# A graph-attention and expert kernel: the products of a graph in the order T, V, scores, attention, and maxima over partitions by TensorE and VectorE

## What was changed

In a graph, TensorE's order T, scores, V, attention becomes T, V, scores, attention. The first two attention products are built in pieces as the row tiles of the probabilities come. The three kinds of maxima over partitions leave GpSimd: TensorE multiplies the column, broadcast to 128x128, by the identity (`spread`), and VectorE reduces the 128 columns of the result. On GpSimd the rows of the second norm are made ahead of the scatter of the graph before. On ScalarE the next graph's normed tiles (`xn_tiles`) and `gate` stand ahead of the first `relu` of the scores; on VectorE the next graph's statistics and `route` stand ahead of the first masked maximum, and `largest` is read at the start of its own graph. The load of x is queued ahead of that of the adjacency.

```diff
@@ -326,6 +327,7 @@
         YF = [t.rearrange("p a j n -> p (a j n)").bitcast(F32)[:, h * SUB * D:(h + 1) * SUB * D].rearrange(
             "p (s d) -> p s d", s=SUB) for t in (XTH[:, :, :, :], XTL[:, :, :, :]) for h in range(2)]
         YF.append(ADJ[:, 0:SUB * D].bitcast(F32).rearrange("p (s d) -> p s d", s=SUB))
+        SPREAD = RB[:, P:4 * P].rearrange("p (c q) -> p c q", c=3)
         HB = [ACC[0], ACC[1]]
         YB = [[ACC[2], ACC[3]], [MT, RB]]
         WX = WV[:, :, :, :].rearrange("p a k n -> p (a k n)").bitcast(F32)[:, 0:(NF + UNITS) * E].rearrange(
@@ -445,12 +447,12 @@
 
             def graph(i, par, last=False):
                 b = 2 * i + par
-                if not last:
-                    load_adj(b + 2)
                 if not (last and par == 1):
                     if not (isinstance(b, int) and b == 0):
                         load_x(b + 1, 1 - par)
                     load_weights(i + par, 1 - par, b + 1)
+                if not last:
+                    load_adj(b + 2)
                 if last and par == 1:
 
                     sp.wait_ge(x2_ready, 4 * (B - 1))
@@ -541,11 +543,6 @@
 
             layernorm_scale(0, 0)
 
-            pool.wait_ge(part_max, 2)
-            pool.partition_all_reduce(mxa[:, 1:3], mx[:, 1:3], P, RMAX).then_inc(all_max, 1)
-            pool.wait_ge(part_max, 7)
-            pool.partition_all_reduce(mxa[:, 0:1], mx[:, 0:1], P, RMAX).then_inc(all_max, 1)
-
             def rows(r, par, turn):
 
                 pool.wait_ge(ln2_scale, 2 * (r + 1))
@@ -569,27 +566,14 @@
                             out=sorted_x, out_offset=bass.IndirectOffsetOnAxis(ap=slot[:, par, c, j:j + 1], axis=0),
                             in_=X2S[:, par, j, :], in_offset=None).then_inc(rows_scattered[par], 16)
 
-            def largest(b):
-
-                pool.wait_ge(chunk_max, b + 1)
-                settle(pool)
-                pool.partition_all_reduce(emxa[:, :], emx[:, :], P, RMAX).then_inc(chunk_max_all, 1)
-
-            largest(0)
-
             def graph(i, par, last=False):
                 b = 2 * i + par
-                r = b - 1
-                static = isinstance(b, int)
-                if not static or b > 0:
-                    layernorm_scale(r, 1)
-                    rows(r, 1 - par, i - 1 + par)
                 if not (last and par == 1):
                     layernorm_scale(b + 1, 0)
-                if not static or b > 0:
-                    scatter(r, 1 - par)
-                if not (last and par == 1):
-                    largest(b + 1)
+                layernorm_scale(b, 1)
+                rows(b, par, i)
+                if not isinstance(b, int) or b > 0:
+                    scatter(b - 1, 1 - par)
 
             graph(0, 0)
             graph(0, 1)
@@ -600,9 +584,6 @@
                 graph(i, 1)
             graph(B // 2 - 1, 0, last=True)
             graph(B // 2 - 1, 1, last=True)
-
-            layernorm_scale(B - 1, 1)
-            rows(B - 1, 1, B // 2 - 1)
 
             def pad(e):
 
@@ -743,6 +724,10 @@
                 settle(act)
                 hi = (W1H if par == 0 else W2H)[:, bass.ds(i, 1), :].rearrange("p o n -> p (o n)")
                 act.activation(hi, wraw[:, :], ACT.Copy, scale=esc[:, 0:1]).then_inc(chunk_high, 1)
+                routed = not isinstance(b, int) or b > 0
+                if routed:
+                    x2_t(b - 1, 0)
+                    x2_t(b - 1, 1)
 
                 def relu(j):
                     act.wait_ge(scores_psum, 4 * b + j + 1)
@@ -755,29 +740,25 @@
                     act.wait_ge(prob_scale, 4 * b + j + 1)
                     act.activation(PR[:, 0, j, :], EX[:, j % 2, :], ACT.Copy, scale=srs[:, j:j + 1]).then_inc(prob_high, 1)
 
-                routed = not isinstance(b, int) or b > 0
+                for j in range(JT):
+                    act.wait_ge(v_psum, 4 * b + j + 1)
+                    act.activation(VV[:, 0, j, :], ACC[j][:, :], ACT.Copy, scale=TO32).then_inc(v_high, 1)
+                    if j == 1 and routed:
+                        x2_t(b - 1, 2)
+                        x2_t(b - 1, 3)
+                if front:
+                    xn_tiles(b + 1, 1 - par)
+                if routed:
+                    gate(b - 1)
                 relu(0)
                 relu(1)
                 for j in range(JT):
-                    if j == JT - 1 and routed:
-                        x2_t(b - 1, 0)
-                        x2_t(b - 1, 1)
                     exp_and_high(j)
                     if j + 2 < JT:
                         relu(j + 2)
-                for j in range(JT):
-                    if j == 2 and routed:
-                        x2_t(b - 1, 2)
-                        x2_t(b - 1, 3)
-                    if j == 3 and front:
-                        xn_tiles(b + 1, 1 - par)
-                    act.wait_ge(v_psum, 4 * b + j + 1)
-                    act.activation(VV[:, 0, j, :], ACC[j][:, :], ACT.Copy, scale=TO32).then_inc(v_high, 1)
                 if front:
                     xt_high(b + 1, 1 - par, [0, 1])
                     mask_t(b + 1, [0])
-                if routed:
-                    gate(b - 1)
                 if front:
                     xt_high(b + 1, 1 - par, [2, 3])
                     mask_t(b + 1, [1])
@@ -846,13 +827,15 @@
 
         @block.vector
         def _(dve):
-            def statistics(b, par, q):
+            def statistics(b, par, q, tiles=range(JT)):
 
                 s_b, s_m_v = ((stats1, meanvar1), (stats2, meanvar2))[q]
-                for j in range(JT):
+                for j in tiles:
                     if q:
                         dve.wait_ge(x1_ready, 4 * b + j + 1)
                     dve.bn_stats(bs[:, q, j, :], Xt(par, j)).then_inc(s_b, 1)
+                if JT - 1 not in tiles:
+                    return
                 dve.wait_ge(s_b, 4 * (b + 1))
                 settle(dve)
                 for j in range(JT):
@@ -969,6 +952,8 @@
                     dve.tensor_scalar(to[:, :], ebits[:, of:of + 1].bitcast(F32), factor, None,
                                       ALU.mult).then_inc(scale_steps, 1)
 
+            dve.wait_ge(max_spread, 2)
+            dve.tensor_reduce(mxa[:, 1:3], SPREAD[:, 1:3, :], AX, ALU.max).then_inc(all_max, 1)
             dve.wait_ge(all_max, 1)
             scales(1, 3, 0, ((g_res, 1, 1.0 / (SPROB * 32.0)), (k_gate, 2, 1.0 / (SX2 * SW))))
             xt_low(0, 0, [0, 1])
@@ -988,6 +973,8 @@
                                   apply_absolute_value=True).then_inc(part_max, 1)
             dve.wait_ge(part_max, 6)
             dve.tensor_reduce(mx[:, 0:1], mxp[:, :], AX, ALU.max).then_inc(part_max, 1)
+            dve.wait_ge(max_spread, 3)
+            dve.tensor_reduce(mxa[:, 0:1], SPREAD[:, 0, :], AX, ALU.max).then_inc(all_max, 1)
             dve.wait_ge(all_max, 2)
             scales(0, 1, 6, ((k_pos, 0, 1.0 / (SX * 32.0)), (k_neg, 0, -1.0 / (SX * 32.0))))
             dve.wait_ge(scale_steps, 12)
@@ -1162,6 +1147,8 @@
 
                 def weight_scale():
 
+                    dve.wait_ge(chunk_spread, b + 1)
+                    dve.tensor_reduce(emxa[:, :], SPREAD[:, 0, :], AX, ALU.max).then_inc(chunk_max_all, 1)
                     dve.wait_ge(chunk_max_all, b + 1)
                     dve.tensor_scalar(emx[:, :], emxa[:, :], 2.0 ** -60, 2.0 ** 60, ALU.max,
                                       ALU.min).then_inc(chunk_scale, 1)
@@ -1178,11 +1165,15 @@
                     dve.wait_ge(t_high_ready, 4 * b + j + 1)
                     dve.scalar_tensor_tensor(out=TT[:, 1, j, :], in0=ACC[j][:, :], scalar=TO32, in1=TT[:, 0, j, :],
                                              op0=ALU.mult, op1=ALU.subtract).then_inc(t_low_ready, 1)
-                    if j == 1:
-                        weight_scale()
+                    if j == 0:
+                        largest(b)
                     if j == 2 and front:
                         mask(b + 1)
 
+                weight_scale()
+                if routed:
+                    x2_low(b - 1, 0)
+                    x2_low(b - 1, 1)
                 dve.wait_ge(chunk_high, b + 1)
                 settle(dve)
                 sl = bass.ds(i, 1)
@@ -1214,48 +1205,47 @@
                     dve.scalar_tensor_tensor(out=PR[:, 1, j, :], in0=EX[:, j % 2, :], scalar=srs[:, j:j + 1],
                                              in1=PR[:, 0, j, :], op0=ALU.mult, op1=ALU.subtract).then_inc(prob_low_ready, 1)
 
-                masked_max(0)
-                masked_max(1)
-                for j in range(JT):
-                    if j == JT - 1 and routed:
-                        x2_low(b - 1, 0)
-                        x2_low(b - 1, 1)
-                    inverse_sum(j)
-                    prob_low(j)
-                    if j + 2 < JT:
-                        masked_max(j + 2)
-
-                if front:
-                    dve.wait_ge(x_loaded[1 - par], 16 * (i + 1 + par))
```

(121 more changed lines are left out.)

## What the kernel has to compute

```python
def layernorm(x): ...                            # over the last axis, eps 1e-5
def gnn(x, graph, weight, wq, wk):               # x: 16 graphs of (512, 512)
    output = x @ weight
    alpha = (x @ wq) @ (x @ wk).T                # (512, 512) of each graph
    alpha = maximum(alpha, 0) * (graph != 0)
    alpha = softmax(alpha, axis=1)               # over the rows n of alpha[n, m]
    return alpha @ output
def ffn(x, Wg, W1, W2):                          # 8192 tokens, 8 experts, capacity width 256
    scores, idx = top_k(x @ Wg, 2)
    combine = scatter(softmax(scores), idx)
    return sum_e combine[:, e] * (relu(x @ W1[e]) @ W2[e])
x = x + gnn(layernorm(x), adj, weight, wq, wk)
x = x + ffn(layernorm(x), Wg, W1, W2)
```

## Baseline

| | before |
|---|---|
| time, median of 3 runs | 1454.49 us (1454.09 to 1456.27) |
| the profiled execution | 1456.71 us, its span 1455.0 us |
| graphs' part of the span | 40 to about 926 us, 53.5 us for a graph in the middle |
| PE busy | 1263.1 us (87%) |
| DVE busy | 779.6 us (54%) |
| ACT busy | 538.6 us (37%) |
| POOL busy | 486.6 us (33%) |

### One profiled run, no edit

The page is one execution under the profiler, slowest core; times in us unless marked ns, Lnnn a source line. Parts: engine busy times, 40 slices in busy tenths (PEclk is TensorE's granted clock), DMA queues, the critical chain, the costliest instruction groups (busy, mean ns, idle before and its releaser), DMA issues. The chain is left out here.

```text
span 1455.0 us, 25360 instructions
## 1 busy us (share of the span) xinstructions
PE 1263.1 (87%) x7776; PEld 722.9 (50%) x7777; DVE 779.6 (54%) x2155; ACT 538.6 (37%) x926; POOL 486.6 (33%) x537
## 2 busy tenths in 40 slices
PE   6979889889889898898898898789989998998980
PEld 4435445444344344354354354466666766766650
DVE  4647566557556566565575574576444444444440
ACT  3425335335335345244254254233333333333320
POOL 1002322422422322322332222445444444434444
PEclk9989999999999999999999999999999999999995
DMA  5111422422322332332322211468777777777765
GB/s 217 44 33 70 161 89 73 155 95 73 146 102 72 127 121 72 117 129 75 117 106 98 89 74 59 167 173 196 151 157 147 161 154 146 147 146 146 148 95 72
DMA packets 64630, 171.80 MB, mean 118 GB/s; under 512 B 7232, under 2 KB 11328, under 8 KB 58432
## 3 DMA queue, kind: packets, MB, share of 16 engines
q0 software_dynamic: 30464, 72.43, 22.8%
q1 hardware_dynamic: 34112, 98.66, 20.2%
HBM read 81.87 MB, written 89.19 MB: 118 GB/s over the span
## 5 line engine op out<-in xcount | busy, mean ns | idle before, releaser
L1362 PE MATMUL ACC<-TT,XTH 128*128 128x512 f16 x512 | 177.0, 432 | 65.2 <-DVE TT L1179 65.2
L568 POOL DMA_INDIRECT sorted_x<-X2S,slot x128 | 127.0, 992 | 253.5 <-DVE X2S L925 217.7
L1362 PE MATMUL ACC<-XN,W1H 128*128 128x256 f16 (+1 forms) x1280 | 196.6, 267 | 1.7 <-DVE XN L1002 1.7
L1362 PE MATMUL ACC<-VV,PR 128*128 128x512 f16 x768 | 174.2, 380 | 0.0
L1362 PE MATMUL ACC<-XN,W1L 128*128 128x256 f16 (+1 forms) x640 | 161.1, 266 | 0.0
L1362 PE MATMUL ACC<-XTH,WM 128*128 128x512 f16 x512 | 156.2, 382 | 3.1 <-DVE WM L996 3.1
L614 POOL DMA_INDIRECT out_dram<-XTL,token x54 | 83.7, 1550 | 205.9 <-issue 93.4
L1362 PE MATMUL ACC<-WV,XTH 128*128 128x512 f16 x512 | 152.3, 379 | 0.0
L1362 PEld LDWEIGHTS ACC<-XN,W1H 128*128 x1280 | 122.2, 102 | 16.5 <-issue 1.9
L1362 PEld LDWEIGHTS ACC<-TT,XTH 128*128 128x128 f16 x512 | 52.2, 107 | 149.5 <-DVE TT L1179 82.9
L1455 PE MATMUL TX<-ident,XBUF 128*128 128x128 f32 x544 | 78.5, 287 | 42.2 <-DVE XN L1002 35.8
(11 more groups left out here) (233 smaller groups left out, 2217.6 us busy)
## 6 DMA issues: line engine op xcount, KB each, us to landing
XBUF<-sorted_x SPq DMA_DIRECT2D x56, 528.0 KB, 5.1
XBUF<-in_x_dram SPq DMA_DIRECT2D x16, 1024.0 KB, 4.8
ADJ<-in_adj_dram SPq DMA_DIRECT2D x16, 1024.0 KB, 4.7
out_dram<-XBUF SPq DMA_DIRECT2D x16, 1024.0 KB, 3.9
wraw<-in_L_ffn_W_dram SPq DMA_DIRECT2D x16, 512.0 KB, 5.7
XBUF<-sorted_x SPq DMA_DIRECT2D x24, 264.0 KB
sorted_x<-X2S,slot POOLq DMA_INDIRECT x128, 3.1
PR<-in_L_gnn_wq_dram SPq DMA_DIRECT2D x1, 1024.0 KB, 5.7
```

The costliest lines, as they stand in the source:

```text
L568: pool.indirect_dma_start(out=sorted_x, out_offset=bass.IndirectOffsetOnAxis(ap=slot[:, par, c, j:j + 1], axis=0), in_=X2S[:, par, j, :], ...
L1362: last = pe.matmul(bank, left(a, k), right(c, k), start=(k == 0 and n == 0), stop=(k == terms - 1 and n == 2))
```

## On the chip

Run time went down by 6.5%.

The kernel with the change takes 1360.93 us (median of 4 runs, 1357.22 to 1365.73), the kernel before, in the same comparison, 1455.38 us. The ratio is 0.9352, with a 95% interval of 0.9313 to 0.9391. The profiled execution took 1364.23 us, its span is 1362.5 us: 92.5 us less than the span before. The two medians of the kernel before, 1455.38 us here and 1452.58 us in the experiments, come from different sets of runs.

The account below looks back on a forecast made before the run. The prediction took TensorE to set the pace where the change acts. Its terms summed as 1454.5 - 111 + 61 = 1404.5 us; it predicted 1403 us, range 1372 to 1432 us.

Parts of the forecast that it names:

- The wait before the scores and the slow matmuls behind it: In the graphs, TensorE's 65.2 us wait for a low part of T and 36 us of slow matmuls over 15 graphs go.
- the sum of the waits that go: TensorE's waits removed in the graphs: one large wait, for a low part of T, 65.2 us in all.
- The exposed softmax: TensorE waits for probabilities behind V and the scores: 3.5 to 4 us of new waiting a graph, 56 us in all.
- The strongest way to slower: In the graphs, softmax wait 5 us or more, attention slow, 8 us lost a graph, near 1465 us; slower had chance 0.04.
- The set-up: Ahead of the graphs: the set-up should give back some 4 us.
- the end of the graphs: Rows made ahead of the scatter should give back the 5.7 us wait there.
- The extra matmuls: Matmuls added on TensorE by the change: 5 us more.
- The rows ahead of the scatter: On GpSimd, this order should give back the 5.7 us wait at the end of the graphs.
- 111 us predicted off: Over the kernel: 65 + 36 us in the graphs, 5.7 us at their end and some 4 us of set-up go.
- 61 us on: Over the kernel: 56 us of new waiting for the softmax and 5 us for extra matmuls are added.

## Afterwards

### Why the prediction was right in its direction and too small in its size

The main cause of the gain is that the reduction over partitions left GpSimd, where it came too late for the low parts of T. With that part alone in the kernel before, and T still directly ahead of the scores, the kernel took 1339.57 us against 1452.58 us, 113 us less; the whole change took 1360.93 us against 1455.38 us. The rest of the change, with the new order in it, costs some 21 us on balance (1360.93 - 1339.57). The prediction was 1403 us, with 1372 us as the lower end. It held that both the move off GpSimd and V between T and the scores take the wait away; the move alone does it, and V is not needed there.

**The wait before the scores and the slow matmuls behind it.** The prediction took away 65 us of waiting and 36 us of slow clock. Both went: the 65.2 us wait is absent in the trace after, and TensorE's busy time in the graphs fell by 35.4 us, as the granted clock there rose from 0.94 to 1.00. The busy time includes the new `spread` matmuls, 3.5 us for the 16 in the graphs, so the clock gave back about 39 us (35.4 + 3.5). The prediction spread its loss over 15 graphs; the long wait stands in 14, and the second graph, where the reduction was over before the scores began, took 48.97 us at a granted clock of 1.00.

The cause was read from one graph of the kernel before: GpSimd's reduction of 0.38 us started after 6.01 us of issue (idle time in which the engine waits for nothing that the profile shows), VectorE stood behind it for 7.84 us, and with it the low parts of T. The rest of that gap showed only with the runs. GpSimd lost time on both sides of the reduction. Its waits in the graphs of the kernel before:

```profile
POOL ve L533 <- issue: 140.9, 16, 35.1
POOL emxa L576 <- issue: 106.6, 15, 21.4
```

The second line is the time ahead of the reductions, the first line the time ahead of the first norm instruction behind them. The longest of each stands at the start (35.06 and 21.43 us), and most of the 35.06 us is no cost of the reduction: VectorE had the statistics for that norm ready only some 7.5 us before it ran, at 71.44 us. Without these two, it is 6.1 us ahead of a reduction (5.77 to 6.77 us) and 7.1 us behind it (6.64 to 7.55 us). In the kernel with the maxima moved alone, GpSimd goes from the last scatter to the norm's factors with no such gap:

```profile
474.18 0.96 POOL L566 DMA_INDIRECT sorted_x<-X2S,slot  x1 [0.31 <-issue]
475.21 0.19 POOL L536 TENSOR_SCALAR ve<-mv 128x4 f32<-128x4 f32 x1
```

The Trainium skill (GPSIMD Engine Reference, section "Instruction dispatch") says that the first call into a freshly loaded GpSimd kernel also pays a load of its code, about 6 us, which the profile shows as no instruction. The 6.01 us ahead of the reduction here is close to that; the 7.50 us ahead of it in the whole change with the reduction back on GpSimd is more. No row shows a load of code, so what GpSimd does in the gap ahead of the reduction, and in the 7.14 us behind it, stays open. What is shown is that the gaps go when the reduction goes.

**The step that failed: the sum of the waits that go.** The prediction counted a single wait in the graphs, 65.2 us. TensorE waited 88.8 us there. It also waited 13.8 us for the next graph's normed tiles (ScalarE behind GpSimd's factors; 8.7 us of it in one wait, in the first graph) and 9.4 us for their transposed low parts (VectorE), and none of either is left with the whole change: 23.2 us that the prediction took for fixed. With the maxima alone the first of the two is already down to 1.4 us, so it too came for the most part from GpSimd's gaps; the second stays, at 9.1 us, and goes only with the rest of the change.

**The exposed softmax, the second term that was off: right in its mechanism and too dear.** The prediction expected the first relu 6.9 us behind V, the last probabilities at about 20 us, 16 to 17 us of work for TensorE in between, and so 3.5 to 4 us of new waiting, 56 us in all. ScalarE in the graph of the kernel after that starts at 435.78 us, whose V and logits end at 459.31 us as the scores begin:

```profile
463.12 2.93 ACT L665 ACTIVATE XN<-XBUF,nb,rr 128x512 f32<-128x512 f32 x4 [3.42 <-POOL nb L542]
465.96 0.28 ACT L690 ACTIVATE gx<-DL,k_gate 128x4 f32<-128x4 f32 x1
466.15 1.06 ACT L734 ACTIVATE RL<-ACC 128x512 f32<-128x512 f32 x2
467.92 0.81 ACT L738 ACTIVATE EX<-RL,sbias,k_pos 128x512 f32<-128x512 f32 x1 [0.72 <-DVE sbias L1194]
...
475.19 0.80 ACT L738 ACTIVATE EX<-RL,sbias,k_pos 128x512 f32<-128x512 f32 x1
```

The first relu starts 7.2 us behind V's last matmuls at 458.91 us, as expected. But four exponentials start within 7.3 us, 2.4 us apart and not 2.7; the last two are only 2.19 us apart, with no relu between them. The last probabilities come at 19.2 us and not at 20, while TensorE is busy for 16.6 us of that time, as forecast. So the waiting is 2.66 us in this graph, 41.8 us in all: 14 us less than forecast.

**The clock across the new waits.** The strongest way to slower was 5 us of waiting a graph with the attention at the slow pace. It did not come: the wait is short and cut in three by pieces of attention. With those products whole, one wait of 6.78 us (107.9 us over the 16 graphs) stood in a graph, the granted clock fell to 0.53 behind it, and the kernel took 1463.05 us, 0.6% slower than the kernel before. The pieces are worth 102 us, 66 us of it in waits (107.9 - 41.8), but only to the new order: in the kernel with the maxima alone, where V stands behind the scores, no wait for probabilities arises.

**The small terms.** The set-up gained 5.0 us where about 4 was expected, and with the maxima alone it gained 5.5 us; the end of the graphs and the experts gained 5.0 us where a 5.7 us wait was expected to go. The extra matmuls were put at 5 us; in the timeline the next instruction starts 0.22 us behind one of them, which makes 3.5 us for 16. The rows ahead of the scatter are worth far more than the 5.7 us in the new order: with the scatter put back in front, TensorE waited 1.69 to 3.09 us behind T in 14 graphs, ran slowly behind that, and the kernel took 1436.03 us, 75.1 us more than with the whole change.

Summed over the span: 111 us predicted off, less 61 us on, is 50 us. The trace shows 23.2 us more waits gone, 14.2 us less new waiting, and about 5 us of small differences, which gives the 92.5 us.

**What the rest of the change is worth.** Against the kernel with the maxima alone, a graph of the whole change takes 2.0 us more (50.17 against 48.15 us), 32.2 us over the graphs. Of these, 30 us are idle time of TensorE (41.8 against 11.8 us), that is the waits for the probabilities less the small ones that went. The part from the experts on takes 8.5 us less (527.5 against 536.0 us). The maxima alone leave in place the 5.7 us wait for the last graph's rows, and with the scatter put back ahead of the rows this wait is back, at 6.21 us, with 531.0 us from the experts on. But with the attention products whole, where no such wait stands, that part took 532.5 us, so the wait is one cause of the 8.5 us and the rest stays open. The order of before with the rows put ahead of the scatter only at the end was not run, nor was that order with the reduction left on GpSimd at another place.

### What to carry to other kernels

When an engine sits idle for "issue" around one short instruction, price the idle time on both sides of it and follow everything that the engine serves later: here a 0.38 us reduction delayed the scale, the next norm and the next tiles. Look also for a stretch that lacks the suspected wait: the second graph of the kernel before, 48.97 us long, already told what a graph takes without it. Sum all the waits of the stretch, and not only the longest, before forecasting what a removed cause gives back. When a change fixes a cause and also reorders the work around it, time the fix alone: the old order already hid the softmax behind V, and the new one exposed it.

### What the runs showed of the hardware

- A `partition_all_reduce` of 0.38 us on GpSimd came with 6.01 us of issue ahead of it, and 7.14 us ahead of the next tensor instruction in the kernel before; where it stood behind the rows and eight indirect DMAs came between it and the next tensor instruction, the figures were 7.50 and 11.09 us. The same maximum by one 128x128 matmul (the next instruction of TensorE started 0.22 us behind it) and a reduction by VectorE (0.28 us) had no such cost.
- A single wait of 2.84 us, 4.20 us or 6.78 us on TensorE was each followed by a time at the lower clock (granted 0.58 over 4.1 us behind the first, 0.53 over 5.3 and 7.0 us behind the other two). A wait of 1.69 us, in the last graph of the kernel with the scatter put back, was too: 1.00 up to the wait, then 0.74 and 0.50. Waits of 1.54, 0.63 and 0.49 us with nine and six matmuls between them left it at 1.00, so a wait of about this length came out either way. The windows around the 1.69 us wait:

```profile
856.00:859.70 3.70, 3.70 (x19) 1.77 (x17) 0.69 (x1) 0.72 (x2) 3.16 (x5) 1.00 0.70 269
861.45:863.10 1.65, 1.54 (x8) 1.27 (x9) 0.33 (x3) 1.13 (x2) 1.65 (x3) 0.74 0.00 0
863.10:865.60 2.50, 2.50 (x8) 0.91 (x6) 1.97 (x3) 0.99 (x3) 0.56 (x1) 0.50 0.02 7
```

The Trainium skill (TensorE: Matmul & The Clock Gate, section "Why this matters for your kernels") advises against long idle gaps between bursts of matmuls. The runs agree; here a gap of 1.69 us was long enough once.
